# Attention rounds of a transformer kernel: other tiles for the weight turns, two projections and the FFN's first product

## The diff under test

In the looped rounds the transposes of the next Wq and Wk go from tiles 13 and 14 to tiles 8 and 9. The next round's projections K01 and Q01 go from behind the tiles to tiles 13 and 14, into the second halves of the two score tiles (banks 4 and 5), which the short tiles don't use. F0 and F1 go to tile position 17, ahead of the second half of AV11, into the same two banks. The looped round thus has six banks in place of four. VectorE reads the banks of tile 9 ahead of the row maximum of tile 10, and at tiles 13 to 15 subtracts the probabilities' remainders before it reads other banks. Of the FFN's four parts the last three now follow Q00, K00 and O2, where they followed Q00, O2 and AV10.

```diff
--- before.py
+++ after.py
@@ -331,22 +331,23 @@
         START = Order(XT + ["Wq", "Wk", "Q00", "Q01", "Wv", "GM", "K00", "K01"] + T8 + ["GN"], ACT_READS, DVE_READS, 2)
 
         BESIDE = {0: ["V0"], 1: ["Q10"], 2: ["K10"], 3: ["V1"], 4: ["K11"], 5: ["Q11"], 6: ["V2", "Wo"],
-                  8: [("AV01", 0, 2), "V3", ("AV01", 2, 4)], 9: [("AV01", 4, 6)], 10: [("AV01", 6, 8)],
-                  11: [("AV00", 0, 2)], 12: ["FT", ("AV00", 2, 4)], 13: ["Wq"], 14: ["Wk"],
-                  15: ["Wv", ("AV11", 0, 2)], 16: [("AV11", 2, 4)], 18: [("AV11", 4, 6), ("AV11", 6, 8)]}
-
-        WITH_TILES = ["V0", "Q10", "K10", "V1", "K11", "Q11", "V2", "Wo", "V3", "AV01", "FT", "AV00", "Wq", "Wk",
-                      "Wv", "AV11"]
-        TILE_BANKS = [0, 1, 0, 1, 0, 1, 0, 1, 1, 0, 0, 1, 0, 1, 0, 1]
-
-        LOWS_FIRST = (6, 9)
+                  8: [("AV01", 0, 2), "V3", ("AV01", 2, 4), "Wq"], 9: [("AV01", 4, 6), "Wk"], 10: [("AV01", 6, 8)],
+                  11: [("AV00", 0, 2)], 12: ["FT", ("AV00", 2, 4)], 13: ["K01"], 14: ["Q01"],
+                  15: ["Wv", ("AV11", 0, 2)], 16: [("AV11", 2, 4)], 17: ["F0", "F1"], 18: [("AV11", 4, 6), ("AV11", 6, 8)]}
+
+        WITH_TILES = ["V0", "Q10", "K10", "V1", "K11", "Q11", "V2", "Wo", "V3", "Wq", "Wk", "AV01", "FT", "AV00", "K01",
+                      "Q01", "Wv", "F0", "F1", "AV11"]
+        TILE_BANKS = [0, 1, 0, 1, 0, 1, 0, 1, 1, 1, 1, 0, 0, 1, 4, 5, 0, 4, 5, 1]
+
+        LOWS_FIRST = (6, 9, 10)
+        PROBS_FIRST = (13, 14, 15)
 
 
         EXP_FIRST = (7,)
         SUMS_LAST = (3, 6)
-        AFTER = ["F0", "F1", "K01", "Q00", "K00", "Q01", "O2", "AV10", "O3", "O0", "H0", "H1", "O1", "FP"]
-
-        FFN_STEPS = {"Q00": 1, "O2": 2, "AV10": 3}
+        AFTER = ["Q00", "K00", "O2", "AV10", "O3", "O0", "H0", "H1", "O1", "FP"]
+
+        FFN_STEPS = {"Q00": 1, "K00": 2, "O2": 3}
 
         LAST_BESIDE = {**BESIDE, 13: ["E0"], 14: ["F0", "F1"], 15: ["E1", ("AV11", 0, 2)], 16: ["E2", ("AV11", 2, 4)],
                        17: ["E3"], 18: ["E4", "E5", ("AV11", 4, 6), ("AV11", 6, 8)]}
@@ -356,7 +357,7 @@
         AFTER_LAST = ["AV10", "O2", "O3", "TQ0", "TQ1", "H0", "H1", "O0", "O1", "TQ2", "TP", "GT", "FP"]
         BANKS_LAST = [5, 2, 3, 6, 7, 0, 4, 1, 5, 2, 3, 4, 6]
         NAMES = WITH_TILES + AFTER
-        BANKS = TILE_BANKS + [0, 2, 3, 1, 0, 2, 3, 1, 0, 2, 3, 1, 0, 2]
+        BANKS = TILE_BANKS + [2, 3, 0, 1, 2, 3, 0, 1, 2, 3]
         ROUND = Order(NAMES, ACT_READS, DVE_READS, BANKS)
         LAST = Order(LAST_TILES + AFTER_LAST, ACT_READS, DVE_READS, LAST_TILE_BANKS + BANKS_LAST)
         banks4 = [gp[0], gp[1], tp[0], tp[1]]
@@ -364,7 +365,7 @@
         start = Round(START, banks4, 0, 0, 0)
 
         def attention_round(u):
-            return Round(LAST if isinstance(u, int) else ROUND, banks8 if isinstance(u, int) else banks4, START.n + u * ROUND.n, START.na + u * ROUND.na,
+            return Round(LAST if isinstance(u, int) else ROUND, banks8, START.n + u * ROUND.n, START.na + u * ROUND.na,
                          START.nd + u * ROUND.nd)
 
         def reads_after(name):
@@ -1161,9 +1162,11 @@
                     quantise_x(u, s)
                     if s >= 1 and s not in SUMS_LAST:
                         recip(u, s - 1)
+                    if s in PROBS_FIRST:
+                        low_p(u, s - LAG)
                     if s >= 1 and s not in LOWS_FIRST:
                         low(finished(s - 1, r), r)
-                    if s >= LAG:
+                    if s >= LAG and s not in PROBS_FIRST:
                         low_p(u, s - LAG)
                     if s in SUMS_LAST:
                         recip(u, s - 1)
@@ -1433,7 +1436,7 @@
                     pe.wait_ge(g_hi, r.acted(before))
                 elif r.order.bank[name] >= 4:
 
-                    pe.wait_ge(exp_done, 2 * NT * PAIRS - {4: 4, 5: 4, 6: 1, 7: 0}[r.order.bank[name]])
+                    pe.wait_ge(exp_done, 2 * NT * r.u + 2 * NT - {4: 4, 5: 4, 6: 1, 7: 0}[r.order.bank[name]])
                 elif r.order.bank[name] >= 2:
 
                     pe.wait_ge(t_lo, r.groups + NTG - (3 - r.order.bank[name]))
@@ -1462,7 +1465,7 @@
                 a, c = int(name[1]), int(name[2])
                 g = free(r, name)
                 w = wT[name[0].lower()]
-                if name[1:] == "00":
+                if a == 0:
 
                     pe.wait_ge(g_lo, r.read("W" + name[0].lower()))
                 for k in range(KT):
@@ -1485,7 +1488,7 @@
                 a, i = s // NT, TILE[s]
 
                 if s == 0:
-                    pe.wait_ge(g_lo, r.d - min(reads_after("Q01"), reads_after("K01")))
+                    pe.wait_ge(g_lo, r.d - min(reads_after(n_) for n_ in ("Q00", "Q01", "K00", "K01")))
                 if s == NT:
                     pe.wait_ge(g_lo, r.read("K11"))
                 if s >= 2:
@@ -1593,7 +1596,7 @@
                         ffn(x_, u, r)
 
             def heads(u, r):
-                r.groups = NTG * u
+                r.u, r.groups = u, NTG * u
                 for s in range(2 * NT):
                     scores(u, s, r)
                     if s >= LAG:
```

## The program it belongs to

```python
xn = _layernorm(x)
k = jnp.einsum('ihd,bpd->biph', W_K, x)
q = jnp.einsum('ihd,bpd->biph', W_Q, x)
v = jnp.einsum('ihd,bpd->biph', W_V, x)
scores = jnp.einsum('biph,biqh->biqp', k, q)
masked = scores * mask - jnp.float32(10000000000.0) * (1.0 - mask)
attn = jax.nn.softmax(masked / jnp.sqrt(jnp.float32(d_head)), axis=-1)
z = jnp.einsum('biqp,biph->biqh', attn, v)
out = jnp.einsum('df,bqf->bqd', W_O, z_flat)
...
h = bitlinear(x, w_fc)
h = jax.nn.gelu(h, approximate=False)
return bitlinear(h, w_proj)
```

## The kernel as it stood

| | before |
|---|---|
| median of 3 runs | 721.54 us (721.17 to 722.53) |
| the profiled execution | 723.24 us, span 721.4 us |
| TensorE matmul busy | 673.1 us (93%) |
| VectorE busy | 525.5 us (73%) |
| ScalarE busy | 379.5 us (53%) |
| GpSimd busy | 197.4 us (27%) |
| mean granted TensorE clock | 0.983 of full speed |

### Profiler output for the unedited kernel

How to read it: one execution, slowest core, us unless ns; L and a number is a source line. 1 busy time by engine, 2 the same in 40 slices (tenths; PEclk the granted TensorE clock), 3 DMA queues, 4 the chain that set the end, 5 groups by cost and what they waited for, 6 DMA issues and landing times.

```text
span 721.4 us, 13881 instructions
## 1 busy us (share of the span) xinstructions
PE 673.1 (93%) x4290; PEld 601.8 (83%) x4290; DVE 525.5 (73%) x1292; ACT 379.5 (53%) x832; POOL 197.4 (27%) x305
## 2 busy tenths in 40 slices
PE   3599999999999999999999999999999878999997
PEld 2488888879888988888788879888988857999997
DVE  5767778667876777676778667876776978776774
ACT  3545646563765466465737563774457654232322
POOL 2323302310331133023202410430134184142313
PEclk9879999999999999999999999999999989999999
DMA  8400200010001001000200020010014109757330
GB/s 290 161 1 16 63 1 0 15 62 0 15 7 55 0 15 38 23 0 15 62 0 0 15 62 0 15 32 1 1 35 120 29 1 194 142 159 135 52 63 20
DMA packets 40254, 34.50 MB, mean 48 GB/s; under 512 B 4994, under 2 KB 39074, under 8 KB 39970
## 3 DMA queue, kind: packets, MB, share of 16 engines
q1 hardware_dynamic: 40226, 34.15, 18.5%
HBM read 24.18 MB, written 9.96 MB: 47 GB/s over the span
## 4 chain that ended last, share of the span: by engine, by line
PE 77%; DVE 13%; ACT 4%; issue 3%; POOL 1%; DMA 0%; DVEq 0%; ACTq 0%
PE gp L1446 12%; PE gp L1448 11%; PE gp L1447 11%; PE tp L1452 8%; PE sc L1496 4%; PE sc L1497 4%; PE sc L1499 4%; PE sc L1783 4%; PE tp L1446 3%; PE tp L1448 2%; PE tp L1447 2%; DVE pT1l L1151 2%; PE tp L1568 2%; PE gp L1452 2%; ACT pT1h L873 1%
## 5 line engine op out<-in xcount | busy, mean ns | idle before, releaser
L701 POOL TENSOR_SCALAR prob<-prob,rinv 128x1024 f32<-128x1024 f32 (+7 forms) x128 | 96.0, 752 | 199.4 <-DVE rinv L1143 199.4
L864 ACT ACTIVATE prob<-sc,nmax 128x1024 f32<-128x1024 f32 (+7 forms) x128 | 95.7, 748 | 91.6 <-DVE nmax L1138 91.6
L1138 DVE CUSTOM_DVE_ANT_1 sc<-sc,mask 128x1024 f32<-128x1024 f32 (+1 forms) x64 | 66.0, 1032 | 37.1 <-PE sc L1499 37.1
L1452 PE MATMUL tp<-ident,prob 128*128 128x128 f32 x576 | 85.0, 275 | 6.1 <-DVE pT1l L1151 4.5
L1452 PEld LDWEIGHTS tp<-ident,prob 128*128 128x128 f32 x576 | 67.4, 140 | 19.2 <-DVE pT1l L1151 10.9
L1151 DVE TENSOR_TENSOR pT1l<-tp,pT1h 128x512 fp32r<-128x512 f32 (+3 forms) x128 | 69.3, 583 | 1.4
L873 ACT ACTIVATE pT1h<-tp 128x512 fp32r<-128x512 f32 (+3 forms) x128 | 59.6, 522 | 19.8 <-PE tp L1452 19.8
L1446 PE MATMUL gp<-pT1h,vh 128*128 128x512 f32 (+2 forms) x128 | 50.1, 391 | 2.6 <-DVE vl L1083 1.9
L1448 PE MATMUL gp<-pT1h,vl 128*128 128x512 f32 (+2 forms) x128 | 46.0, 360 | 0.0
L1447 PE MATMUL gp<-pT1l,vh 128*128 128x512 f32 (+2 forms) x128 | 45.9, 358 | 0.0
L873 ACT ACTIVATE pT0h<-tp 128x512 fp32r<-128x512 f32 (+1 forms) x64 | 26.5, 441 | 36.6 <-PE tp L1452 36.5
(11 more groups left out here) (510 smaller groups left out, 2067.9 us busy)
## 6 DMA issues: line engine op xcount, KB each, us to landing
qk_scratch<-stagh SPq DMA_DIRECT2D x16, 256.0 KB, 3.5
st_q<-qk_scratch SPq DMA_DIRECT2D x16, 192.0 KB, 5.1
st_k<-qk_scratch SPq DMA_DIRECT2D x16, 192.0 KB, 5.8
raw_q<-in_L_attn_W_Q_dram SPq DMA_DIRECT2D x8, 256.0 KB, 2.6
raw_k<-in_L_attn_W_K_dram SPq DMA_DIRECT2D x8, 256.0 KB, 2.8
raw_v<-in_L_attn_W_V_dram SPq DMA_DIRECT2D x8, 256.0 KB, 3.0
raw_q<-in_L_attn_W_O_dram SPq DMA_DIRECT2D x8, 256.0 KB, 2.5
qk_scratch<-stagl SPq DMA_DIRECT2D x8, 256.0 KB, 3.2
```

The source lines that it names most:

```text
L701: nc.gpsimd.tensor_scalar(prob[s % 4][:, 0:w], prob[s % 4][:, 0:w], rinv[:, s % 4:s % 4 + 1], 1.0, ALU.mult, ALU.mult).then_inc(pn_done, 1)
L864: nc.scalar.activation(prob_view(prob[s % 4], TILE[s]), score_view(sc[s % 2], TILE[s]), ACT.Exp, scale=-1.0, bias=nmax[:, s % 4:s % 4 + 1] ...
L1138: nc.vector.tensor_tensor_reduce(score_view(sc[s % 2], i), score_view(sc[s % 2], i), mask_view(i), -1.0, 3e38, ALU.add, ALU.min, nmax[:, s ...
L1452: last = nc.tensor.transpose(g[:, k * P:(k + 1) * P], b, idn)
```

## Timing with the edit

The kernel now needs 1.1% more time.

| | before | after |
|---|---|---|
| median | 721.72 us (721.17 to 722.53, 4 runs) | 730.0 us (727.46 to 731.0, 4 runs) |
| ratio | 1 | 1.0108, 95% interval 1.0081 to 1.0136 |
| span of the profiled execution | 721.4 us | 728.2 us |
| a looped round, the first left out | 67.10 to 67.15 us | four of 67.81 to 67.85 us, two of 69.26 and 69.29 us |

The change made the kernel slower by 8.3 us. A round is counted here from its first score matmul to that of the next. The first round has low-clock stretches left over from the start in both kernels (69.9 us before, 70.5 after), so the others show the change more clearly. The last round, with its own table, took 65.09 us from one second FFN product to the next and now takes 64.88.

A forecast was written before the change was run, and what follows sets the result against it. TensorE was taken as almost always busy in the seven looped rounds of 67.1 us; holes filled less waits added gave +0.95 us a round, +6.6 us in all, so 728 us, between 715 and 733, with chance 0.73 for slower.

The forecast's parts named there:

- The holes beside the tiles: Tiles 12 to 15 of a looped round: TensorE's waits, counted as 1.8 us, should be filled by two projections (2.8 us).
- A new wait of 0.35 us for V3's remainder before Wq at tile 8: Tile 8, bank 1: V3's remainder ends about 0.35 us after TensorE would reach Wq, adding that to a round.
- The wait before O0: Behind the last values: AV10's remainder ends near 9.8 us, TensorE wants it at 7.7; 2.1 to 2.5 us each round.
- The sum: Each looped round: -1.8 + 0.35 + 2.4 = +0.95 us, times seven +6.6 us.
- The strongest way to the other side: VectorE's chain without gaps, O0 waiting under 1 us, holes filled: a round loses 0.8 us, about 716 us; faster: chance 0.2.
- That the last round hardly moves: The last round keeps its own table, so its time was expected to hardly change.

## Afterwards

### Why the prediction was right, and what it left out

The main cause of the slowdown is a wait that the change made behind the tiles, in each of the seven looped rounds: TensorE sits idle 1.92 us before O0, until VectorE has made AV10's remainder. VectorE did that remainder only after the FFN's scaling and clipping, because the new table puts the last FFN part behind O2 and no longer behind AV10. With AV10's remainder put back ahead of the scaling, and nothing else changed, the wait fell to 0.47 us and the kernel took 716.8 us against 730.0.

- **The holes beside the tiles, put at 1.8 us a round.** Nearly right, at 1.66. TensorE's time beside the tiles grew by 3.35 us (48.70 to 52.05) for 4.65 us of added work (two projections of 1.4 us, F0 and F1 together 1.85). That is 1.30 us gained net, or 1.66 with the new wait of the next point taken out. The kernel with the part beside the tiles alone (F0, F1 and the FFN's order left as before) took 716.8 us.
- **A new wait of 0.35 us for V3's remainder before Wq at tile 8.** Measured 0.36 us.
- **The wait before O0, put at 2.1 to 2.5 us and entered in the sum as 2.4.** The mechanism was right and the size a little high. AV10's remainder was forecast to end 9.8 us behind AV11's product and ended 9.58 behind it (297.94 to 307.52); TensorE was forecast to want it at 7.7 us and was ready at 7.56 (305.50). From the statistics to the end of AV10's remainder, put at 8.4 us, the chain took 8.14, without idle time; in the kernel before it had 0.68 us of idle time (0.37 and 0.31), of which the forecast took off only 0.5. The distance from O3's last to O0's first matmul is 2.20 us against 0.12 in a row, so 2.08 us are lost. The forecast's own working, 9.8 less 7.7, gives 2.1; the 2.4 that went into the sum has no working behind it.
- **The sum, +0.95 us a round and +6.6 us for seven.** Measured: +0.7 us in a round at full clock (67.85 against 67.13), so 5.0 us for seven. The term that was too large is the wait before O0. With 2.1 in its place the sum would have been +0.65 us a round and 4.6 us, close to the 5.0. That the forecast of 728 us lies so near the measured 730.0 is thus in part luck: the 0.3 us a round too much stood in for a cost that the sum didn't have, which follows.
- **What was left out: the clock.** TensorE's granted clock fell from 2.4 to 1.2 GHz behind this wait in three of seven rounds in one trace of the changed kernel and in four of seven in another, and each of the fully measured falls cost 1.35 to 1.6 us. With the wait lengthened to 3.05 us, by a needless 1.2 us operation of VectorE in each round, it fell in six of seven (one execution, 745.8 us). In the four variants with waits of 0 to 0.85 us every looped round after the first had the same length within 0.1 us, with no such fall. So some 4 to 6 us of each of the two traced executions of the changed kernel are a second cost of the same idle time. The two costs together (5.0 and 4.3 us) are more than the 6.8 us between the traces of before and after, because the kernel before lost 2.8 us to the low clock in its first round and the changed kernel only about 1.2 there besides its fall, because its start was 0.7 us shorter, and the last round 0.2. The Trainium skill ("TensorE: Matmul & The Clock Gate", Part 1) says that the array is slowed by default and that recent activity releases it. The falls behind an idle stretch agree with it.
- **The strongest way to the other side: with a chain quick enough O0 would wait under 1 us, and the time be 716 us.** It didn't come by itself, because VectorE starts the statistics only behind AV11's remainder although Gelu has been done for 2.2 us. Such a chain was built: with the statistics moved ahead of that remainder the wait was 0.85 us and the time 719.0 us, and with AV10's remainder ahead of the scaling as well the kernel took 713.7 us, 1.15% below the kernel before.
- **That the last round hardly moves.** It became 0.2 us shorter.

What was not tried: the transposes of Wq and Wk at tiles 8 and 9 by themselves, and VectorE's orders of reads at tiles 10 and 13 to 15 by themselves. The share of each in the gain beside the tiles stays open.

### What to carry to other kernels

Work that fills the holes of one stage is taken from another, where it may have covered somebody's chain; before moving it, follow the longest chain of the stage that gets shorter and see where each of its readers waits. On an engine with a fixed order, sort the operations by when another engine needs them: a 0.7 us remainder behind 1.5 us of work that nobody yet wanted turned a gain of 5 us into a loss of 8 us (716.8 and 730.0 us, against 721.7 before). An operation made ready early gains nothing until its reader's place in that order is moved as well.

### What the runs showed of the hardware

TensorE's granted clock can fall behind an idle stretch of only 1.9 us, in a stage that had been busy for some 60 us with the clock at 1.00. It isn't certain at that length (three and four of seven rounds, two executions), was frequent at 3.05 us (six of seven, one execution), and wasn't seen at 0.85 us and below. Such a fall cost 1.35 to 1.6 us at the shorter length and 1.2 to 2.4 us at the longer. That it also widens the spread of the kernel's time isn't shown: the changed kernel's four times span 3.5 us, but eight of the kernel before, with no such wait, span 2.3 us (720.32 to 722.65).

The switch from exp's to Gelu's table took 1.28 us and the Gelu began 0.02 us after it (294.65 + 1.28, then 295.95). The Trainium skill ("ScalarE: Activation LUTs", What ACT_TABLE_LOAD costs) gives the same 1,283 ns. It adds a drain of about 1,380 ns to each switch, which this trace doesn't show: the copy before the load ended at 294.63 and the load began at 294.65.
